# Opening of a two-layer kernel: order of the first loads, memsets and table load

## The chip, the cores and the metric

The kernel runs on one core of one Trainium2 chip. The metric is the device time of one execution in microseconds. The core has five engines that run side by side and meet only through semaphores: TensorE (PE, the matrix array; its weight loads are listed as PEld), VectorE (DVE), ScalarE (ACT), GpSimd (POOL) and SyncE (SP). ACT and SP also issue DMAs here, each on a queue of its own; the queue of SP is listed as q1, that of ACT as q10.

## The reference

Two transformer layers in fp32 on x of shape (4, 512, 256), each an attention and a mixture of experts, each with a layer norm ahead and a residual around it. Only the first attention, with latent keys and queries, is touched:

```python
x = x + _L0_attn_ref(_layernorm(x, axis=-1), ...)   # latent attention: this is where the change lies
x = x + _L0_ffn_ref(_layernorm(x, axis=-1), ...)    # 64 experts, top 8, and a shared one
x = x + _L1_attn_ref(_layernorm(x, axis=-1), ...)   # causal attention with linear biases
x = x + _L1_ffn_ref(_layernorm(x, axis=-1), ...)    # 8 experts, top 2, with a capacity

# _L0_attn_ref, 16 heads of 128, latent of 64 for keys and values, of 192 for queries
c_kv = _lin(hidden_states, W_DKV_w, W_DKV_b)
k = _lin(c_kv, W_UK_w, W_UK_b).reshape(b, s, H, D)
v = _lin(c_kv, W_UV_w, W_UV_b).reshape(b, s, H, D)
c_q = _lin(hidden_states, W_DQ_w, W_DQ_b)
q = _lin(c_q, W_UQ_w, W_UQ_b).reshape(b, s, H, D)
probs = softmax(einsum('bqhd,bkhd->bhqk', q, k) / sqrt(D))
output = _lin(einsum('bhqk,bkhd->bqhd', probs, v).reshape(b, s, H * D), W_O_w, W_O_b)
```

## The kernel before, in words

The program is a row of phases (`latent`, the experts of the first layer, the attention and the experts of the second, `combine`); between two phases all engines meet at a barrier. x stays in SBUF as 16 tiles of 128 tokens by 256, four tiles for each of the four batches.

Inside a phase each engine has its own instruction stream, written out by hand in one block per engine; an engine runs its stream in order, and a `wait_ge` holds everything behind it. A DMA that an engine issues is an instruction in that stream as well.

The phase `latent` opens like this.

- SP issues the load of x of batch 0, of the query weights `w_uq`, and of x of batches 1 to 3 (`load_x`, L316). Much later in its stream come the bias rows of the heads (`load_bias`, L323) and the clearing of a DRAM buffer from `zeros`.
- ACT issues seven small loads (L638: `w_dkv`, `w_dq` and five bias vectors, all counted on `small_loaded`), then `w_uk` (L639, needed with `w_uq` by the absorbed weights), `w_uv` (L640) and `w_o` (L641), which are needed by the jobs "values" and "bias" after the tenth head. Then it computes the standard deviations of batch 0 (`deviations`, L647, a square root, whose table is loaded just ahead of it).
- DVE starts with four memsets on `c_first` and `q_low`, then takes the statistics of batch 0 (L786, L789), waits for ACT's square root, inverts it (L794) and normalises four tiles into `xn` (L893).
- POOL makes two constants, the identity matrix, six memsets of rows of later operands, and last the memset of `zeros`.
- PE waits for the identity, the constants and the seven small loads, then works through the pieces of `prepare` for batch 0: TURN0 and TURN1 (transposes of `xn`, L452; ACT copies them to `xnT`, L656), LATENT (L468; ACT L662, DVE L803), ROWS (L457, L458; ACT L667), QUERY1 and QUERY2 (L468; ACT L672, L676). Each piece has its own PSUM bank. Then come the absorbed weights (`absorb`, L476 and L477, for four groups of four heads), KEYBIAS, and the loop over the pairs, two for each of 16 heads of each of four batches.

In the loop over heads, ACT's exponentials, POOL's scaling by the inverse sums, PE's transposes and DVE's splits alternate; side jobs (the pieces of `prepare` for the next batch, "values", "bias", the output projection) are put between heads. The statistics of batches 1 to 3 are taken by DVE in the first four rounds of that loop.

Of the kernel before, what the change touches and what calls it, by code (L numbers as in the profile page):

```python
# [18 lines left out]
F32 = mybir.dt.float32  # L19
F32R = mybir.dt.float32r  # L20
U32 = mybir.dt.uint32
ACT = mybir.ActivationFunctionType
AX = mybir.AxisListType

P = 128
B, S, D = 4, 512, 256
NT = B * S // P
# [4 lines left out]
H0, HD0, KV, QC = 16, 128, 64, 192  # L32
KA = KV + 1
SPLIT = 97
# [146 lines left out]
def latent(nc, x, ident, eps, psum, banks, dispatched, ins):  # L181
# [5 lines left out]
    with ExitStack() as ctx:  # L187
        sb = lambda n, s, d=F32: ctx.enter_context(nc.sbuf_tensor("l_" + n, s, d))
# [4 lines left out]
        HU = 2 * P  # L193
        HG0 = 4
        PIECES = 7
        scale_q = float(1.0 / np.sqrt(np.float32(HD0)))

        w_dkv, w_dq = sb("w_dkv", [P, DC, KV]), sb("w_dq", [P, DC, QC])
# [2 lines left out]
        w_uq, w_uk, w_uv = sb("w_uq", [P, H0, QC + 1]), sb("w_uk", [P, H0, KA]), sb("w_uv", [P, H0, KA])  # L201
        w_o = sb("w_o", [P, H0, D])

        stats, meanvar = sb("stats", [P, NT, 6]), sb("meanvar", [P, NT, 2])
        std, rstd = sb("std", [P, NT]), sb("rstd", [P, NT])
        xn, xnT = sb("xn", [P, QT, D]), sb("xnT", [P, DC, S])

        A1_hi, A2_hi, A2_lo = (sb(n, [P, H0, P], F32R) for n in ("A1_hi", "A2_hi", "A2_lo"))
# [5 lines left out]
        c_first, c_second = sb("c_first", [SPLIT, 2, S], F32R), sb("c_second", [P, 2, S], F32R)  # L214
# [3 lines left out]
        q_hi, q_low = sb("q_hi", [P, 2, S], F32R), sb("q_low", [SPLIT, 2, S], F32R)  # L218
# [5 lines left out]
        zeros = UT[:, 1, :, :].rearrange("p k n -> p (k n)")[:, 0:CT * D]  # L224
# [3 lines left out]
        small_loaded, uqk_loaded, uvo_loaded = sem("small_loaded"), sem("uqk_loaded"), sem("uvo_loaded")  # L228
        made, consts, rows_zeroed, rows_set, A_zeroed, c_zeroed = (
            sem(n) for n in ("made", "consts", "rows_zeroed", "rows_set", "A_zeroed", "c_zeroed"))  # L230
        stats_done, meanvar_done, std_done, rstd_done = (
            sem(n) for n in ("stats_done", "meanvar_done", "std_done", "rstd_done"))
        normed, side_made, side_hi, side_lo, copied = (
            sem(n) for n in ("normed", "side_made", "side_hi", "side_lo", "copied"))
        A_made, A_hi_done, A_lo_done, A_dup_done = (sem(n) for n in ("A_made", "A_hi_done", "A_lo_done", "A_dup_done"))
        q_made, q_hi_out, q_low_out, filled = sem("q_made"), sem("q_hi_out"), sem("q_low_out"), sem("filled")
# [5 lines left out]
        zero_set, cleared = sem("zero_set"), sem("cleared")  # L242
# [44 lines left out]

        TURN0, TURN1, LATENT, ROWS, QUERY1, QUERY2, KEYBIAS = range(PIECES)

# [20 lines left out]
        with nc.Block() as block:  # L310
            @block.sync
            def _(sp):
                xv = ins["hidden"].rearrange("b (t p) d -> p (b t) d", p=P)

                def load_x(b):
                    sp.dma_start(x[:, QT * b:QT * b + QT, :], xv[:, QT * b:QT * b + QT, :]).then_inc(x_loaded[b], 16)  # L316

                def load_bias(hh):
                    b, h = divmod(hh, H0)
                    if h == 0:  # L320
                        sp.wait_ge(side_lo, lo_count(numbers["prepare", b, KEYBIAS]))
                    for part, row in ((kb[0], KV), (kb[1], SPLIT - 1)):
                        sp.dma_start(q_low[row:row + 1, hh % 2, :].bitcast(F32), part[h:h + 1, b % 2, :].bitcast(F32)) \  # L323
                            .then_inc(bias_loaded[hh % 2], 16)

                load_x(0)
                sp.dma_start(w_uq[:, :, :], ins["w_uq"].rearrange("(h p) k -> p h k", p=P)).then_inc(uqk_loaded, 16)
                for b in range(1, B):
                    load_x(b)
                sp.wait_ge(filled, 1)  # L330
                for hh in range(2):
                    load_bias(hh)
                sp.wait_ge(zero_set, 1)
                for e in range(E1):
                    sp.dma_start(dispatched[e * CAP:(e + 1) * CAP, :].rearrange("(p r) d -> p (r d)", p=P),
                                 zeros).then_inc(cleared, 16)
                for hh in range(2, HEADS):
                    sp.wait_ge(scored, 2 * (hh - 2) + 2)
                    load_bias(hh)
                for loaded in bias_loaded:  # L340
                    sp.wait_ge(loaded, 32 * (HEADS // 2))
                sp.wait_ge(cleared, 16 * E1)

            @block.gpsimd
            def _(pool):
                pool.memset(ones_row[:, :], 1.0).then_inc(consts, 1)
                pool.memset(eps[:, :], EPS).then_inc(consts, 1)
                identity_matrix(pool, ident, made)
# [5 lines left out]
                pool.wait_ge(rows_zeroed, 1)  # L354
                pool.memset(cq2_ones[KV:KA, :, :].bitcast(F32), 1.0).then_inc(rows_set, 1)
                pool.memset(cq2_ones[SPLIT - 1:SPLIT, :, :].bitcast(F32), 1.0).then_inc(rows_set, 1)
                pool.wait_ge(rows_set, 2)
                pool.memset(zeros, 0.0).then_inc(zero_set, 1)

                def normalise(b):  # L360

# [41 lines left out]

                copy_latent(0)
                copy_query(0)
                pool.wait_ge(zero_set, 1)
                for g in range(H0 // HG0):
                    double(g)
                pool.wait_ge(A_hi_done, 13)
# [3 lines left out]
                for k in range(PAIRS):  # L413
                    scale(k + 1)
                    hh = k // 2
                    if k % 2 == 0 and hh > 0 and side_job(hh - 1) is not None:
                        kind, b, i = side_job(hh - 1)
# [16 lines left out]
            def _(pe):  # L434
# [138 lines left out]
                def mixes(k):  # L573
# [15 lines left out]
                                      start=False, stop=False)  # L589
                    m.then_inc(mixed, 1)  # L590

                pe.wait_ge(made, 2)
                pe.wait_ge(consts, 1)
                pe.wait_ge(small_loaded, 16 * 7)
                for i in range(KEYBIAS):
# [33 lines left out]
            def _(act):  # L629
# [7 lines left out]
                for to, of in small:  # L637
                    act.dma_start(to, of).then_inc(small_loaded, 16)  # L638
                act.dma_start(w_uk[:, :, :], ins["w_uk"].rearrange("(h p) k -> p h k", p=P)).then_inc(uqk_loaded, 16)  # L639
                act.dma_start(w_uv[:, :, :], ins["w_uv"].rearrange("(h p) k -> p h k", p=P)).then_inc(uvo_loaded, 16)  # L640
                act.dma_start(w_o[:, :, :], ins["w_o"].rearrange("(h p) k -> p h k", p=P)).then_inc(uvo_loaded, 16)  # L641

                def deviations(b, batches, n):

                    act.wait_ge(meanvar_done, QT * (b + batches))
                    at = slice(QT * b, QT * (b + batches))
                    act.activation(std[:, at], meanvar[:, at, 1], ACT.Sqrt, bias=eps[:, 0:1]).then_inc(std_done, 1)  # L647
# [90 lines left out]
                    act.copy(u_part[:, :], ps_u[KV:2 * KV, :]).then_inc(part_out, 1)  # L738

                act.wait_ge(consts, 2)  # L740
                deviations(0, 1, 0)
                act.wait_ge(small_loaded, 16 * 7)
                for i in range(KEYBIAS):
                    prepare(0, i, banks[2 + i])
                for g in range(H0 // HG0):
                    absorb(g)
# [26 lines left out]

            @block.vector
            def _(dve):
                dve.memset(c_first[KV:SPLIT, :, :].bitcast(F32), 0.0).then_inc(c_zeroed, 1)
                dve.wait_ge(c_zeroed, 1)
                dve.memset(c_first[KV:KA, :, :].bitcast(F32), 1.0)
                dve.memset(c_first[SPLIT - 1:SPLIT, :, :].bitcast(F32), 1.0)
                dve.memset(q_low[KV:SPLIT, :, :].bitcast(F32), 0.0).then_inc(filled, 1)  # L780

                def statistics(t0, t1):
                    for t in range(t0, t1):
# [108 lines left out]
                for t in range(QT):  # L892
                    dve.tensor_scalar(xn[:, t, :], x[:, t, :], meanvar[:, t, 0:1], rstd[:, t:t + 1],  # L893
                                      ALU.subtract, ALU.mult).then_inc(normed, 1)
                dve.wait_ge(small_loaded, 16 * 7)
                for i in range(KEYBIAS):
                    prepare(0, i, banks[2 + i])
# [1377 lines left out]
```

## Time and profile before

| | |
|---|---|
| median of 3 runs | 2141.64 us (2137.3 to 2145.08) |
| the profiled execution | 2136.82 us |
| its span | 2135.2 us |
| PE busy | 1769.1 us (83%) |
| DVE, ACT, POOL busy | 1116.2, 890.8, 717.7 us |
| mean granted clock of PE | 0.907 |

The profile is of one execution. The span runs from the first recorded instruction to the last; times of rows are microseconds from its start. A row of the timeline names start, duration, engine, line, operation, the tile that is written and those that are read, and in brackets how long the engine was idle ahead of it and what ended that. "ACTq" and "SPq" rows are the issue of a DMA by that engine, not its transfer.

### The profile page before, as it was taken

To read this page: it belongs to the slowest core of one execution; us is meant where nothing else is said; L and a number is where in the kernel's file an instruction comes from. 1 tells how busy PE (TensorE), PEld (TensorE's weight loads), DVE (VectorE), ACT (ScalarE), POOL (GpSimd) and SP (SyncE) were. 2 spreads that over 40 slices of the span, in tenths; PEclk is the share of its full clock that TensorE was granted. 3 is DMA by queue.
4 is the path that set the end of the run, shared out by engine and by line. 5 is a ranking of instruction groups with operands and counts; after the bars stand their busy time and mean duration, and the time that the engine had idled before them with its cause. 6 is when DMAs were issued, how large, how long until landed. Compare 5 with 4: busy or idle time off the path is not lost. (4 is left out here: it accounts for less than half of the span.)

```text
span 2135.2 us, 35578 instructions
## 1 busy us (share of the span) xinstructions
PE 1769.1 (83%) x11482; PEld 1462.2 (68%) x11482; DVE 1116.2 (52%) x2691; ACT 890.8 (42%) x1885; POOL 717.7 (34%) x667
## 2 busy tenths in 40 slices
PE   4899999999994599999999995588888740999990
PEld 2678788788874488888888884355555530899980
DVE  2776677777774334443444444376676540535432
ACT  2666676667661223332333221266576420222210
POOL 2444545445543234443444332000000115133326
PEclk8899999999995699999999998698998955999995
DMA  4200000000000222222222210000000013323304
GB/s 133 100 1 2 1 2 2 1 2 1 2 1 1 87 90 89 85 68 93 89 88 73 80 63 11 20 2 2 1 1 1 2 40 110 108 86 106 110 19 130
DMA packets 84126, 101.61 MB, mean 48 GB/s; under 512 B 16734, under 2 KB 60127, under 8 KB 83935
## 3 DMA queue, kind: packets, MB, share of 16 engines
q1 hardware_dynamic: 72477, 83.10, 12.2%
q0 software_dynamic: 4480, 13.64, 2.0%
q10 hardware_dynamic: 7044, 3.43, 0.6%
q8 instruction: 51, 0.84, 0.2%
q14 instruction: 74, 0.61, 0.1%
HBM read 82.55 MB, written 17.32 MB: 47 GB/s over the span
## 5 line engine op out<-in xcount | busy, mean ns | idle before, releaser
L401 POOL TENSOR_TENSOR l_probs<-l_probs,l_inverses 128x512 f32<-128x512 f32 x256 | 260.9, 1042 | 294.1 <-DVE l_inverses L875 294.1
L1323 POOL TENSOR_TENSOR scaled<-gate,weight 128x512 f32<-128x512 f32 x132 | 170.7, 1293 | 330.0 <-ACT gate L1277 330.0
L1356 DVE TENSOR_TENSOR hidden<-psum,scaled 128x512 f32<-128x512 f32 x132 | 91.3, 692 | 345.9 <-POOL scaled L1323 345.9
L1277 ACT ACTIVATE gate<-psum 128x512 f32<-128x512 f32 x132 | 79.0, 599 | 381.8 <-PE psum L1223 381.8
L862 DVE TENSOR_REDUCE l_neg_max<-psum 128x2 f32<-128x1024 f32 x128 | 156.5, 1222 | 81.3 <-PE psum L561 80.9
L1223 PE MATMUL psum<-xT_hi,w_hi 128*128 128x512 f32 x528 | 166.0, 396 | 13.6 <-POOL w_lo L1330 13.5
L721 ACT ACTIVATE l_probs<-psum,l_neg_max 128x512 f32<-128x512 f32 x256 | 175.2, 698 | 1.4 <-DVE l_neg_max L862 1.3
L730 ACT CAST l_probsT_hi<-psum 128x512 fp32r<-128x512 f32 x256 | 139.4, 596 | 74.1 <-PE psum L569 73.9
L868 DVE TENSOR_TENSOR l_probsT_lo<-psum,l_probsT_hi 128x512 fp32r<-128x512 f32 x256 | 163.6, 674 | 12.1 <-ACT l_probsT_hi L730 12.0
L1236 PE MATMUL psum<-w_hi,hidden_hi 128*128 128x256 f32 x528 | 151.7, 287 | 17.2 <-DVE hidden_lo L1361 14.0
L1223 PE MATMUL psum<-xT_lo,w_hi 128*128 128x512 f32 x528 | 164.0, 391 | 0.0
L1223 PE MATMUL psum<-xT_hi,w_lo 128*128 128x512 f32 x528 | 163.5, 391 | 0.0
L569 PE MATMUL psum<-ident,l_probs 128*128 128x128 f32 x1024 | 141.7, 279 | 13.1 <-POOL l_probs L401 12.7
L1236 PE MATMUL psum<-w_hi,hidden_lo 128*128 128x256 f32 x528 | 150.5, 285 | 0.0
L1236 PE MATMUL psum<-w_lo,hidden_hi 128*128 128x256 f32 x528 | 150.4, 285 | 0.0
L569 PEld LDWEIGHTS psum<-ident,l_probs 128*128 128x128 f32 x1024 | 121.8, 143 | 39.1 <-POOL l_probs L401 23.4
L1663 ACT ACTIVATE probs<-neg_scores,neg_max 128x512 f32<-128x512 f32 (+3 forms) x258 | 131.0, 556 | 38.4 <-DVE neg_max L1720 24.1
L583 PE MATMUL psum<-l_probsT_hi,l_c_parts 128*128 128x256 f32 x512 | 146.3, 306 | 0.2 <-DVE l_UT L886 0.2
L1595 PE MATMUL psum<-ident,probs 128*128 128x128 f32 x640 | 110.9, 299 | 32.4 <-DVE probsT L1728 26.5
L1595 PEld LDWEIGHTS psum<-ident,probs 128*128 128x128 f32 x640 | 77.4, 149 | 79.8 <-DVE probsT L1728 44.2
L1720 DVE CUSTOM_DVE_ANT_0 neg_scores<-psum,biases 128x512 f32<-128x512 f32 (+3 forms) x260 | 118.7, 489 | 19.4 <-ACT probs L1663 18.3
L1361 DVE TENSOR_TENSOR hidden_lo<-hidden,hidden_hi 128x512 fp32r<-128x512 f32 x132 | 120.2, 910 | 4.0 <-ACT hidden_hi L1283 3.9
(271 smaller groups left out, 4235.4 us busy)
## 6 DMA issues: line engine op xcount, KB each, us to landing
weight<-comb_dram SPq DMA_DIRECT2D x264, 128.0 KB, 2.8
w<-in_w SPq DMA_DIRECT2D x16, 1024.0 KB, 5.4
w_raw<-in_w_gu SPq DMA_DIRECT2D x33, 256.0 KB, 2.9
dispatched_dram<-l_UT SPq DMA_DIRECT2D x8, 640.0 KB, 6.1
rows<-dispatched_dram SPq DMA_DIRECT2D x8, 640.0 KB, 6.4
returned_dram<-outs POOLq DMA_DIRECT2D x8, 640.0 KB, 3.9
w_raw<-in_w_d SPq DMA_DIRECT2D x33, 128.0 KB, 2.9
x<-in_hidden SPq DMA_DIRECT2D x4, 512.0 KB, 10.9
```

The source lines that it names most:

```text
L401: pool.tensor_tensor(probs[:, q, :], probs[:, q, :], inverses[:, k % 4, i:i + 1].to_broadcast([P, S]), ALU.mult).then_inc(scaled, 1)
L569: m = pe.transpose(ps_t[i][:, c * P:(c + 1) * P], probs[:, 2 * (k % 2) + i, c * P:(c + 1) * P], ident[:, :])
L583: m = pe.matmul(to, c_parts[:, par, c, :], probsT_hi[:, i, c, :], start=(c == 0), stop=(c == QT - 1))
L721: m = act.activation(probs[:, q, :], ps_s[q], ACT.Exp, bias=neg_max[:, k % 4, i:i + 1], accum_out=sums[:, k % 4, i:i + 1])
L730: act.copy(probsT_hi[:, k % 2, :, i * P:(i + 1) * P], ps_t[i].rearrange("p (k n) -> p k n", k=QT)).then_inc(hi_done, 1)
L862: dve.tensor_reduce(neg_max[:, k % 4, :], two, AX.X, ALU.max, negate=True).then_inc(maxed, 1)
L868: dve.tensor_tensor(probsT_lo[:, k % 2, :, at], ps_t[i].rearrange("p (k n) -> p k n", k=QT), probsT_hi[:, k % 2, :, at].bitcast(F32), ALU. ...
L1223: m = pe.matmul(to, w[:, p, at:at + P], xs[:, c, b * S:(b + 1) * S], start=(w is w_hi and xs is xT_hi and c == 0), stop=(w is w_lo and c = ...
L1236: m = pe.matmul(ps_o[b % 2][:, q * D:(q + 1) * D], hs[:, u, q * P:(q + 1) * P], w[:, p, GU:GU + D], start=(first and q % 2 == 0 and j == 0 ...
L1323: pool.tensor_tensor(scaled[:, u, :], gate[:, u, :], weight[:, buffer, :], ALU.mult).then_inc(scaled_done, 1)
L1595: m = pe.transpose(ps_t[k % 2][:, j * P:(j + 1) * P], probs[:, k % 8, j * P:(j + 1) * P], ident[:, :])
L1663: act.activation(probs[:, k % 8, 0:keys(k)], neg_scores[:, k % 8, 0:keys(k)], ACT.Exp, bias=neg_max[:, i:i + 1], scale=-1.0).then_inc(expe ...
```

## The change

The query weights and x of batch 0 are loaded as before; the loads of x of batches 1 to 3 wait on SP until the first transposes of batch 0 are done. On ACT, a square root of one element per partition into a new tile `warm` comes ahead of the deviations, and the issues of `w_uv` and `w_o` move behind the two copies of the transposed x. On DVE, the four memsets move behind the normalisation. On POOL, the memset of `zeros` moves to the front, and the wait ahead of `double` counts the two copies instead. PE waits for `zeros` at its start; a loop of matmuls on `zeros` that could follow has a count of 0 (`WARM`), so it issues nothing.

```diff
+        WARM = 0
...
-        std, rstd = sb("std", [P, NT]), sb("rstd", [P, NT])
+        std, rstd, warm = sb("std", [P, NT]), sb("rstd", [P, NT]), sb("warm", [P, 1])
...
                 load_x(0)
                 sp.dma_start(w_uq[:, :, :], ins["w_uq"].rearrange("(h p) k -> p h k", p=P)).then_inc(uqk_loaded, 16)
+                sp.wait_ge(side_made, 1)
                 for b in range(1, B):
                     load_x(b)
...
             def _(pool):
+                pool.memset(zeros, 0.0).then_inc(zero_set, 1)
                 pool.memset(ones_row[:, :], 1.0).then_inc(consts, 1)
...
-                pool.wait_ge(rows_set, 2)
-                pool.memset(zeros, 0.0).then_inc(zero_set, 1)
...
                 copy_latent(0)
                 copy_query(0)
-                pool.wait_ge(zero_set, 1)
+                pool.wait_ge(copied, 2)
                 for g in range(H0 // HG0):
                     double(g)
...
+                pe.wait_ge(zero_set, 1)
                 pe.wait_ge(made, 2)
+                for _ in range(WARM):
+                    pe.matmul(banks[0], ident[:, :], zeros[:, 0:S], start=True, stop=True)
                 pe.wait_ge(consts, 1)
                 pe.wait_ge(small_loaded, 16 * 7)
...
                 act.dma_start(w_uk[:, :, :], ins["w_uk"].rearrange("(h p) k -> p h k", p=P)).then_inc(uqk_loaded, 16)
-                act.dma_start(w_uv[:, :, :], ins["w_uv"].rearrange("(h p) k -> p h k", p=P)).then_inc(uvo_loaded, 16)
-                act.dma_start(w_o[:, :, :], ins["w_o"].rearrange("(h p) k -> p h k", p=P)).then_inc(uvo_loaded, 16)
...
                 act.wait_ge(consts, 2)
+                act.activation(warm[:, :], eps[:, :], ACT.Sqrt)
                 deviations(0, 1, 0)
                 act.wait_ge(small_loaded, 16 * 7)
-                for i in range(KEYBIAS):
+                for i in (TURN0, TURN1):
+                    prepare(0, i, banks[2 + i])
+                act.dma_start(w_uv[:, :, :], ins["w_uv"].rearrange("(h p) k -> p h k", p=P)).then_inc(uvo_loaded, 16)
+                act.dma_start(w_o[:, :, :], ins["w_o"].rearrange("(h p) k -> p h k", p=P)).then_inc(uvo_loaded, 16)
+                for i in range(LATENT, KEYBIAS):
                     prepare(0, i, banks[2 + i])
...
             def _(dve):
-                dve.memset(c_first[KV:SPLIT, :, :].bitcast(F32), 0.0).then_inc(c_zeroed, 1)
-                dve.wait_ge(c_zeroed, 1)
-                dve.memset(c_first[KV:KA, :, :].bitcast(F32), 1.0)
-                dve.memset(c_first[SPLIT - 1:SPLIT, :, :].bitcast(F32), 1.0)
-                dve.memset(q_low[KV:SPLIT, :, :].bitcast(F32), 0.0).then_inc(filled, 1)
...
                     dve.tensor_scalar(xn[:, t, :], x[:, t, :], meanvar[:, t, 0:1], rstd[:, t:t + 1],
                                       ALU.subtract, ALU.mult).then_inc(normed, 1)
+                dve.memset(c_first[KV:SPLIT, :, :].bitcast(F32), 0.0).then_inc(c_zeroed, 1)
+                dve.wait_ge(c_zeroed, 1)
+                dve.memset(c_first[KV:KA, :, :].bitcast(F32), 1.0)
+                dve.memset(c_first[SPLIT - 1:SPLIT, :, :].bitcast(F32), 1.0)
+                dve.memset(q_low[KV:SPLIT, :, :].bitcast(F32), 0.0).then_inc(filled, 1)
                 dve.wait_ge(small_loaded, 16 * 7)
                 for i in range(KEYBIAS):
                     prepare(0, i, banks[2 + i])
```

## Rows read from the trace of the kernel before

**Rows 1.** Timeline of PE: start, duration, operation, idle before and its releaser.

```profile
20.34 1.94 PE L452 MATMUL psum<-ident,l_xn 128*128 128x128 f32 x8 [20.34 <-DVE l_xn L893]
22.96 3.54 PE L468 MATMUL psum<-l_xnT,l_w_dkv 128*64 128x512 f32 x4 [0.68 <-ACT l_xnT L656]
...
37.24 0.43 PE L476 MATMUL psum<-l_w_uk,l_w_uq 128*128 128x65 f32 x2
...
136.74 1.98 PE L468 MATMUL psum<-l_xnT,l_w_dq 128*128 128x512 f32 x4
```

**Rows 2.** Timeline of DVE in the opening, from its last memset.

```profile
4.72 0.91 DVE L780 MEMSET l_q_low<- 33x1024 f32 x1 [0.25 <-issue]
5.67 1.41 DVE L786 BATCH_NORM_STATS2 l_stats<-x 128x6 f32<-128x256 f32 x4
6.99 0.36 DVE L789 BATCH_NORM_AGGREGATE l_meanvar<-l_stats 128x2 f32<-128x6 f32 x4
...
27.34 0.74 DVE L803 SCALAR_TENSOR_TENSOR l_c_second<-psum,l_b_dkv_col,l_c_second 64x512 fp32r<-64x512 f32 x1 [6.49 <-ACT l_c_second L662]
```

**Rows 3.** Timeline of the opening: DMA issues of SP and ACT, ACT's own work.

```profile
0.94 0.45 SPq L316 DMA_DIRECT2D x<-in_hidden  x1
...
5.07 0.38 ACTq L639 DMA_DIRECT2D l_w_uk<-in_w_uk  x1
5.48 4.17 ACTq L640 DMA_DIRECT2D l_w_uv<-in_w_uv  x1
...
9.67 7.86 ACTq L641 DMA_DIRECT2D l_w_o<-in_w_o  x1
17.62 1.28 ACT L647 ACT_TABLE_LOAD   x1 [17.62 <-issue]
18.92 0.30 ACT L647 ACTIVATE l_std<-l_meanvar,eps 128x4 f32<-128x4 f32 x1
...
22.32 0.59 ACT L656 COPY l_xnT<-psum 128x512 f32<-128x512 f32 x1 [0.21 <-PE psum L452]
...
37.35 0.68 ACT L676 ACTIVATE l_cq<-psum,l_b_dq 64x512 fp32r<-64x512 f32 x1 [2.22 <-PE psum L468]
```

**Rows 4.** Windows: stretch, length, busy time (instructions) by engine, granted clock, DMA share, GB/s.

```profile
70.00:480.00 410.00, 395.26 (x2338) 326.60 (x2339) 298.96 (x496) 280.61 (x655) 206.66 (x206) 0.97 0.01 2
```

**Rows 5.** DMA issues of the opening: count, KB each, us from issue to landing.

```profile
x<-in_hidden SPq DMA_DIRECT2D x1, 512.0 KB, 4.5
...
l_w_uk<-in_w_uk ACTq DMA_DIRECT2D x1, 520.0 KB, 12.9
...
l_q_low<-l_kb_hi SPq DMA_DIRECT2D x4, 2.0 KB, 1.9
```

**Rows 6.** DMA queue of ACT, whole span: packets, MB, share of 16 engines.

```profile
q10 hardware_dynamic: 7044, 3.43, 0.6%
```

**Rows 7.** The same queue, from 0 to 9 us.

```profile
q10 hardware_dynamic: 862, 0.27, 12.8%
```

**Rows 8.** DMA queue of SP, from 0 to 5 us.

```profile
q1 hardware_dynamic: 680, 0.64, 40.9%
```

**Rows 9.** DMA queue of SP, from 4 to 5 us.

```profile
q1 hardware_dynamic: 379, 0.33, 98.5%
```

**Rows 10.** Windows of the opening: columns as in rows 4, granted clock third from the end.

```profile
26.00:29.50 3.50, 3.50 (x21) 2.67 (x21) 0.74 (x1) 0.68 (x1) 0.60 (x1) 1.00 0.00 0
30.00:36.00 6.00, 6.00 (x9) 2.19 (x9) 1.18 (x2) 1.06 (x2) 0.00 (x0) 0.50 0.00 0
37.00:46.00 9.00, 5.92 (x65) 5.54 (x64) 4.56 (x11) 7.32 (x13) 3.05 (x5) 1.00 0.01 2
47.00:60.00 13.00, 10.27 (x23) 6.17 (x23) 3.78 (x7) 3.82 (x8) 0.19 (x1) 0.50 0.35 139
```

**Rows 11.** Both DMA queues, from 5 to 6 us.

```profile
q1 hardware_dynamic: 418, 0.32, 107.9%
q10 hardware_dynamic: 11, 0.01, 2.7%
```

## Prediction

> **What bounds the kernel now.** The change touches only the opening of the first phase, so I read the engines in order of time there. The first matrix work is the transposes of the normalised x of batch 0, at 20.34 us, and the array has been idle from the start of the span until then [rows 1]. The row names the normalisation on VectorE as releaser, so I follow that back. VectorE had its statistics of batch 0 finished at 6.99 + 0.36 = 7.35 us [rows 2] and then waited for the standard deviation from ScalarE. ScalarE did not compute it until 18.92 us [rows 3], and the reader is to see why: not because data was missing, but because its own instruction stream was occupied with issuing DMAs. The issue of w_uk took 0.38 us, that of w_uv 4.17 us and that of w_o 7.86 us. Only at 9.67 + 7.86 = 17.53 us was ScalarE free; then came the table load (1.28 us) and the square root. So 12.03 us of two issues, for weights that nothing needs yet, stand on the path that starts the program.
>
> Does a shift of that start reach the end? After the opening the array is the bound: in the head loop it is busy 395.26 of 410 us [rows 4], and every later phase stands behind a barrier of all engines. A start that comes earlier by a certain time, with the same work and gaps behind it, ends earlier by that time.
>
> **What the change removes: two issues ahead of the square root.** The order on ScalarE becomes: small loads, w_uk, table load with the warming square root, deviations. The issue of w_uk ends at 5.07 + 0.38 = 5.45 us [rows 3]; the table is then loaded by 5.45 + 0.09 + 1.28 = 6.82 us (0.09 is what lay between the end of the w_o issue and the load before), and the added square root of one element per partition costs at most the 0.30 us of the real one: 7.1 us. That is before the statistics are in, so the added instruction costs nothing. Its cover ends if the statistics came before 7.1 us.
>
> **VectorE: four memsets moved behind the normalisation.** The last of them ended at 5.63 us, and the statistics began at 5.67 us [rows 2]. The x of batch 0 lands at 0.94 + 4.5 = 5.44 us [rows 5]. Without the memsets the statistics can start at about 5.48, so 0.19 us earlier: the mean and variance are done at 7.16, and the square root starts at about 7.2 us. From the start of the square root to the first transpose took 20.34 - 18.92 = 1.42 us. **The normalised x would let the array start at 8.62 us.** The memsets in their new place fill some 4.4 us (four of 0.91 and the gaps between) from about 9.1 to 13.5 us. VectorE's next work, the low part of the latent, was at 27.34 us [rows 2] and moves to about 17, so they stay hidden, with 3 us to spare.
>
> **GpSimd: the 1.2 us memset of zeros goes to the front.** It delays the constants and the identity by its length, to about 3 us, and the end of GpSimd's memsets is where it was, since the sum is the same. The array's new wait on it is over long before 8 us. The wait on two copies that replaces the one on zeros sits behind those same copies. Nothing is charged for either.
>
> **What is late next: the small loads.** The array and ScalarE wait for all seven small loads before the first transpose and the first copy. Their landing is in no row, because nothing had to wait for them. I bound it from the packets. The queue of ScalarE moved 7044 packets over the run [rows 6]. Three large weights have 2048 rows each, the small loads have 770 pieces by their shapes (256, 256, 1, 64, 128, 64, 1), and the 130 left over fit 16 for each of the eight DMAs that are spread over the DMA engines and one for each of the two of a single row. So the small loads hold 770 + 5 x 16 + 2 = 852 packets. By 9.0 us that queue had moved 862 [rows 7]: the small loads were through just before 9.0 us. From last packet to landing I take what x of batch 0 shows: its 512th packet went at about 5 - (680 - 512)/379 = 4.56 us [rows 8, 9], it landed at 5.44, so 0.9 us. **The small loads land at about 9.9 us**, later than the normalised x. Up to 9.0 us the queue of SP is filled as before, with x of batch 0 and w_uq; only the descriptors of the three further loads of x and of w_uv are no longer in line. So the lower bound of this term is that the small loads come sooner and the normalised x decides (8.62 us); the upper, that they finish as they did (9.9 us). I take 9.9, the row nearest to it, for the early stretch of both queues is the same work in the same order. **The gain is 20.34 - 9.9 = 10.4 us** (at the other end 11.7).
>
> **What the moved DMAs cost in their new place.** The three loads of x now wait for the first transposes on SP's queue; only they, and the bias rows much later, stand behind that wait. Their data is read by statistics inside the head loop. The issues of w_uv and w_o now stand in ScalarE's stream after its two copies of transposed x, the second of which ends at 22.91 - 10.4 = 12.5 us [rows 3]. Lower bound: 0.4 us each, as w_uk took with its queue short. Upper bound: 12.03 us again, which holds ScalarE until 24.5 us. What is queued behind is the copies of LATENT, ROWS, QUERY1 and QUERY2; the array does not wait for the first three of these until the absorbed weights, and QUERY2's copy was at 37.35 us [rows 3], so is due at 26.95. The three earlier copies need about 1.7 us, 24.5 + 1.7 = 26.2: even the upper bound fits. Should the hold last longer than before, each microsecond beyond about 25.2 shows in full. I charge 0. w_uk landed at 5.07 + 12.9 = 18.0 us before [rows 5]; the matmuls that read it were at 37.24 us [rows 1] and move to 26.8, so even its old landing is in time. w_uv and w_o are first used after the tenth head.
>
> **The array's clock.** Neither version warms the array. The granted clock reads 1.00 at the start, but LATENT's four matmuls, at 22.96 us, took 3.54 us together, and the same four-fold group of that line in the head loop took 1.98 us [rows 1]: the array began at the lower of its two levels (1.2 GHz), after 20 us of idling. Later rows show 0.50 for 30 to 36 us and for 47 to 60 us and 1.00 in between [rows 10]. After the change the array still begins after idling, and the order of its work and the gaps that follow the first transpose stay. I take 0 for the difference; what a change of level would cost is priced in rivals 2 and 3.
>
> **Weighed against the Trainium skill.** Between 5 and 6 us, with both queues supplied, SP's queue moved 418 packets and ScalarE's 11 [rows 11]. The Trainium skill, in "DMA: Bandwidth & Descriptors", section "Queues, rings and completion order", says that each DMA engine takes turns between the queues that have work. By that rule the small loads would be through by about 7 us and the normalised x would decide; in this one microsecond the trace speaks against it, though not in later ones.
>
> **Rivals.**
> 1. *The small loads are early.* In the stretch from 5 to 6 us ScalarE's queue may have been held by descriptors of the w_uv and x loads that are now gone. The last small load is issued by 5.07 us, and a bias row of 2 KB on a short queue landed 1.9 us after its issue [rows 5]: 7.0 us, less than 8.62. Gain 11.7, so 2129.9 us. Against it: the 11 packets came when w_uv was barely issued.
> 2. *The clock takes the gain back.* If the array stays at the lower level throughout the opening, the stretches at 26 to 29.5 and 37 to 46 us (3.50 + 5.92 us busy at 1.00) take up to 3.54/1.98 - 1 = 0.8 of themselves more, 7.5 us: 2131.2 + 7.5 = 2138.7 us. No difference to measure.
> 3. *Slower.* The same lower level goes on into the head loop, where the array is the bound: 0.8 us lost for each us. It turns the sign from 2138.7 when about 12 us of the loop run so (2148). At 20 us it gives 2138.7 + 16 = 2154.7 us. For it: the lower level came back several times in the opening. Against: the loop reads 0.97 over 410 us [rows 4], and nothing in its feeding is changed.
>
> **How the numbers follow.** The profiled execution took 2136.82 us, 1.62 more than its span, so the sum there is 2126.4 us. The median of the three runs is 2141.64, 4.8 above the profiled one; from it the forecast is **2131.2 us**. Chances: forecast 0.58, rival 1 0.22, rival 2 0.14, rival 3 0.06. A measurement of this kernel can tell about 0.3%, 6.4 us, from no change: faster 0.80, same 0.14, slower 0.06. The three runs lie within 7.8 us, so about 4 us either way belong to any single case; the range takes 2129.9 less 4 and rival 2: 2126 to 2138.5.
>
> **What would show it.** Right: the square root at about 7.2 us; the first transpose near 9.9 us with ScalarE and the array released by a small load; LATENT's matmuls some 10.4 us earlier; memsets on VectorE between 9 and 14 us with nobody waiting; the absorbed weights starting near 26.8 us. Wrong: the copies of LATENT to QUERY2 late behind an issue that lasts past 25 us; the first transpose at 8.6 us (rival 1); granted clock of 0.50 where the present rows read 1.00 (rivals 2 and 3).

## The result, and the profile of the changed kernel

The changed kernel takes 2130.3 us (median of 6 runs, 2123.01 to 2135.05); the kernel before took 2143.36 us beside it (6 runs, 2137.3 to 2145.7). The ratio is 0.994 [0.9919, 0.9961]: faster by 0.6%, which is 13.1 us by the medians. The profiled execution took 2128.9 us, with a span of 2127.3 us and a mean granted clock of 0.905, 7.9 us less than the one before (0.907). Busy time on the array is the same in both, 1769.1 us, so nothing was saved in work; it was saved in waiting. The views are read in the order in which the prediction went through them.

ScalarE's timeline of the changed kernel (start, duration, engine, line, operation, idle before and its releaser; ACTq rows are DMA issues):

```profile
5.07 0.38 ACTq L643 DMA_DIRECT2D l_w_uk<-in_w_uk  x1
5.48 1.28 ACT L743 ACT_TABLE_LOAD   x1 [5.48 <-issue]
6.77 0.20 ACT L743 ACTIVATE l_warm<-eps 128x1 f32<-128x1 f32 x1
6.99 0.30 ACT L649 ACTIVATE l_std<-l_meanvar,eps 128x4 f32<-128x4 f32 x1
10.68 0.59 ACT L658 COPY l_xnT<-psum 128x512 f32<-128x512 f32 x1 [3.39 <-PE psum L453]
...
11.48 0.43 ACTq L748 DMA_DIRECT2D l_w_uv<-in_w_uv  x1
11.95 4.08 ACTq L749 DMA_DIRECT2D l_w_o<-in_w_o  x1
16.07 0.68 ACT L664 ACTIVATE l_c_second<-psum,l_b_dkv_col 64x512 fp32r<-64x512 f32 x1 [4.01 <-PE psum L469]
...
26.24 0.68 ACT L678 ACTIVATE l_cq<-psum,l_b_dq 64x512 fp32r<-64x512 f32 x1 [1.98 <-PE psum L469]
```

The square root is at 6.99 us instead of 18.92 [rows 3]: ScalarE sits in no issue when the statistics are ready. The two issues now take 0.43 and 4.08 us, and the second ends at 16.03 us, just ahead of LATENT's copy at 16.07. QUERY2's copy is at 26.24 us instead of 37.35.

VectorE's timeline from the first statistics (the second fence is the part of the normalisation that runs at 8.3 us, taken alone), and the last row of GpSimd's timeline in the opening:

```profile
5.28 1.41 DVE L788 BATCH_NORM_STATS2 l_stats<-x 128x6 f32<-128x256 f32 x4 [5.28 <-DMA x<-in_hidden]
6.60 0.36 DVE L791 BATCH_NORM_AGGREGATE l_meanvar<-l_stats 128x2 f32<-128x6 f32 x4
7.32 0.18 DVE L796 RECIPROCAL l_rstd<-l_std 128x4 f32<-128x4 f32 x1 [0.36 <-ACT l_std L649]
7.54 2.15 DVE L895 TENSOR_SCALAR l_xn<-x,l_meanvar,l_rstd 128x256 f32<-128x256 f32 x4
9.96 0.91 DVE L897 MEMSET l_c_first<- 33x1024 f32 x1 [0.27 <-issue]
...
13.46 0.91 DVE L901 MEMSET l_q_low<- 33x1024 f32 x1 [0.25 <-issue]
16.88 0.74 DVE L805 SCALAR_TENSOR_TENSOR l_c_second<-psum,l_b_dkv_col,l_c_second 64x512 fp32r<-64x512 f32 x1 [2.50 <-ACT l_c_second L664]
```

```profile
7.93 1.12 DVE L895 TENSOR_SCALAR l_xn<-x,l_meanvar,l_rstd 128x256 f32<-128x256 f32 x1
```

```profile
7.91 0.99 POOL L359 MEMSET l_cq_ones<- 1x1024 f32 x1
```

The statistics start with the landing of x, 0.39 us earlier than behind the memsets [rows 2]. The memsets run from 9.96 to 14.37 us and nobody waits: the low part of the latent at 16.88 us is released by ScalarE, not by them. One of the four normalisations, however, takes 1.12 us, and it lies beside GpSimd's last memset.

The array's timeline:

```profile
9.50 1.94 PE L453 MATMUL psum<-ident,l_xn 128*128 128x128 f32 x8 [9.50 <-DVE l_xn L895]
12.11 3.29 PE L469 MATMUL psum<-l_xnT,l_w_dkv 128*64 128x512 f32 x4 [0.67 <-ACT l_xnT L658]
...
19.75 6.45 PE L469 MATMUL psum<-l_xnT,l_w_dq 128*128 128x512 f32 x8
26.13 0.44 PE L477 MATMUL psum<-l_w_uk,l_w_uq 128*128 128x65 f32 x2
```

The first transpose is 10.84 us earlier than before and the absorbed weights 11.1 us [rows 1]. Later the shift is smaller: 9.0 us at the first matmul on w_uv (162.5 before, 153.5 after) and still 9.0 at the end of the latent phase (642.7 and 633.7); 9.9 at the last matmul of the first experts (1292.6 and 1282.7), 5.5 at the first scores of the second attention (1373.8 and 1368.3), and 7.9 at the end. The end of the profiled pair therefore understates the opening.

The first 2.1 us go early in the head loop, and not to the clock. From the array's first row behind the absorbed weights to the first matmul on w_uv it is busy 104.3 us before (from 48.3 to 162.5) and 103.9 after (from 37.2 to 153.5), but the stretch is 116.3 us long instead of 114.2. Two rows of SP and of the array from it:

```profile
56.13 0.75 SPq L324 DMA_DIRECT2D l_q_low<-l_kb_lo  x1
59.13 0.66 PE L561 MATMUL psum<-l_c_second,l_q_hi 128*128 128x512 f32 x1 [2.97 <-issue]
```

Ahead of this matmul the array waits in the kernel for the bias rows of a head, and SP issues these rows behind the eight DMAs that clear the DRAM buffer. The row names no DMA as its releaser, so that the 2.97 us are a wait for the bias rows is read from the kernel's order and these times; no run shows it by itself. Before, the array had no such idle time there: it came to the same work slower, with a granted clock of 0.66 from 48.3 to 71.1 us against 0.80 from 37.2 to 60 us after.

The DMA queues of SP (q1) and ScalarE (q10) from 5 to 6 us: packets, MB, share of 16 engines; then the second alone from 0 to 9 us:

```profile
q1 hardware_dynamic: 425, 0.33, 109.2%
q10 hardware_dynamic: 5, 0.00, 1.2%
```

```profile
q10 hardware_dynamic: 864, 0.27, 12.8%
```

Both read as before [rows 7, 11]: ScalarE's queue is held back in that microsecond although the loads of x and w_uv are no longer queued. From 0 to 8.7 us and from 0 to 8.9 us the second queue reads:

```profile
q10 hardware_dynamic: 852, 0.26, 13.0%
```

```profile
q10 hardware_dynamic: 852, 0.26, 12.8%
```

It stands at 852 packets, which is the number that the prediction had worked out for the small loads: their last packet had gone by 8.7 us.

### The profile page after: what moved, and what is told of

The parts are those of the page before. It is cut to its first block and busy times, and to the rows that moved or that the text cites. A ratio compares the mean times of both kernels' runs of the same rounds, so it can differ in the third digit from the quotient of the medians.

```text
span 2127.3 us, 35578 instructions
## 1 busy us (share of the span) xinstructions
PE 1769.1 (83%) x11482; PEld 1463.8 (69%) x11482; DVE 1117.5 (53%) x2691; ACT 890.8 (42%) x1886; POOL 717.0 (34%) x667
## 3 DMA queue, kind: packets, MB, share of 16 engines
q1 hardware_dynamic: 72477, 83.10, 12.4%
## 5 line engine op out<-in xcount | busy, mean ns | idle before, releaser
L864 DVE TENSOR_REDUCE l_neg_max<-psum 128x2 f32<-128x1024 f32 x128 | 156.4, 1222 | 82.2 <-PE psum L562 81.8
```

The source lines that it names most:

```text
L864: dve.tensor_reduce(neg_max[:, k % 4, :], two, AX.X, ALU.max, negate=True).then_inc(maxed, 1)
```

## Experiments

**The moved issues alone.** The kernel before, with nothing changed but the place of the two issues:

```diff
-                act.dma_start(w_uv[...], ...)
-                act.dma_start(w_o[...], ...)
...
-                for i in range(KEYBIAS):
+                for i in (TURN0, TURN1):
+                    prepare(0, i, banks[2 + i])
+                act.dma_start(w_uv[...], ...)
+                act.dma_start(w_o[...], ...)
+                for i in range(LATENT, KEYBIAS):
                     prepare(0, i, banks[2 + i])
```

> The kernel before with one part of the change alone: the issues of w_uv and w_o move behind ScalarE's two copies of the transposed x. Theory (ScalarE's issues held up the square root, and the small loads come next): the square root at about 7.4 us (statistics after the memsets end at 7.35, table loaded from 5.5), the first transpose at 9.4 to 9.9 us, so nearly the whole 10.8 us of the shift that the changed kernel shows. Rival (holding back the three loads of x is what frees the queues for the small loads): the first transpose not before 11 us, with the square root early all the same.

Measured: 2131.03 us against 2140.1, ratio 0.9958 [0.9942, 0.9975]. The first transpose is at 10.15 us. ScalarE's timeline:

```profile
7.43 1.28 ACT L645 ACT_TABLE_LOAD   x1 [7.43 <-DVE l_meanvar L791]
8.73 0.30 ACT L645 ACTIVATE l_std<-l_meanvar,eps 128x4 f32<-128x4 f32 x1
...
12.55 5.00 ACTq L744 DMA_DIRECT2D l_w_o<-in_w_o  x1
17.59 0.68 ACT L660 ACTIVATE l_c_second<-psum,l_b_dkv_col 64x512 fp32r<-64x512 f32 x1 [4.88 <-issue]
```

This part alone brings the first transpose forward by 20.34 - 10.15 = 10.19 of the 10.84 us. The table load waits for the mean and variance, as the square root does that it belongs to, which puts the root 1.3 us later than I had expected. From the root to the first transpose it takes 10.15 - 8.73 = 1.42 us, as before. LATENT's copy is held by the issue here (its matmuls end at 12.77 + 3.41 = 16.18), and it costs nothing: the absorbed weights start 26.91 - 10.15 = 16.8 us behind the first transpose, against 16.6 in the changed kernel and 16.9 before, and no row of the array between LATENT and them has an idle time ahead of it.

**The issues put back.** The changed kernel, with the two issues again behind w_uk's:

```diff
                 act.dma_start(w_uk[...], ...)
+                act.dma_start(w_uv[...], ...)
+                act.dma_start(w_o[...], ...)
...
-                act.dma_start(w_uv[...], ...)
-                act.dma_start(w_o[...], ...)
                 for i in range(LATENT, KEYBIAS):
```

> The changed kernel with the two issues put back ahead of the square root, all else as changed. Theory: the gain goes for the most part. The w_o issue ended in the kernel before when the packets of w_uk had been taken; with the loads of x held back these go by about 12 us instead of 17, so the issue ends at about 12.5 us, the square root follows at once (the table is loaded behind the issues) and the first transpose is at about 15 to 16 us. If the length of an issue does not depend on what the queue drains: first transpose at 20.3 us as before. Rival (the loads of x were the cause): first transpose near 9.5 us.

Measured: 2134.87 us, ratio 0.9972 [0.9957, 0.9988]; the first transpose is at 15.93 us, 6.43 later than in the changed kernel. ScalarE's timeline:

```profile
5.47 4.21 ACTq L644 DMA_DIRECT2D l_w_uv<-in_w_uv  x1
9.70 3.38 ACTq L645 DMA_DIRECT2D l_w_o<-in_w_o  x1
13.11 1.28 ACT L745 ACT_TABLE_LOAD   x1 [13.11 <-issue]
```

Even the table is loaded only behind them, as the mechanism wants. The issue of w_o is 7.86 - 3.38 = 4.48 us shorter than before: the three loads of x, the only other transfers whose place changed, now wait. In the twelve profiles w_o's issue ends between 13.08 and 17.55 us, and ScalarE's queue has then moved 3096 to 3467 packets: that fits an issue that ends when its queue has drained far enough, and not after a time of its own. So the two parts of the change, the moved issues and the held loads of x, overlap: the moved issues take 10.19 us out of the kernel before, but putting them back costs only 6.43.

**The loads of x not held back.** The changed kernel without SP's wait:

```diff
-                sp.wait_ge(side_made, 1)
                 for b in range(1, B):
                     load_x(b)
```

> The changed kernel without SP's wait, so the three loads of x follow w_uq at once as before. Theory (the small loads' 852 packets end at about 8.9 us whatever follows w_uq): first transpose at 9.4 to 9.6 us, as changed. Rival (descriptors of the x loads hold up the small loads): first transpose 0.5 to 2 us later than in the changed kernel.

Measured in one run: 2126.76 us, the first transpose at 9.61 us, 869 packets on ScalarE's queue by 9 us. ScalarE's timeline:

```profile
12.01 5.49 ACTq L748 DMA_DIRECT2D l_w_o<-in_w_o  x1
17.55 0.68 ACT L663 ACTIVATE l_c_second<-psum,l_b_dkv_col 64x512 fp32r<-64x512 f32 x1 [5.37 <-issue]
```

Holding x back moves neither the first transpose nor the small loads. It shortens the issue of w_o in its new place from 5.49 to 4.08 us, which the cover takes: here LATENT's copy is late behind the issue, and the absorbed weights still start at 25.08 us, 15.5 behind the first transpose.

**The small loads taken out of the path.** The array and ScalarE wait for them only ahead of LATENT:

```diff
-                pe.wait_ge(small_loaded, 16 * 7)
                 for i in range(KEYBIAS):
+                    if i == LATENT:
+                        pe.wait_ge(small_loaded, 16 * 7)
                     prepare(0, i, banks[2 + i])
...
-                act.wait_ge(small_loaded, 16 * 7)
                 for i in (TURN0, TURN1):
...
+                act.wait_ge(small_loaded, 16 * 7)
                 for i in range(LATENT, KEYBIAS):
```

> The changed kernel with the waits of the array and of ScalarE for the seven small loads moved behind the transposes and their copies, ahead of LATENT, whose weights they bring. Theory (the small loads release the array at 9.50 us): the first transpose falls to the normalised x, the second tile of which ends at 9.05 us: 9.15 us. Rival (it is the normalised x already that releases the array): first transpose stays at 9.5 us.

Measured in one run: 2122.43 us. The array's timeline:

```profile
9.19 1.94 PE L453 MATMUL psum<-ident,l_xn 128*128 128x128 f32 x8 [9.19 <-DVE l_xn L896]
```

So at 9.50 us in the changed kernel it is a small load that releases the array, although the row names the normalisation; the difference is 0.31 us, and without that wait the normalised x decides, at 9.19 us. The long normalisation is here too (2.17 us for the four).

**GpSimd kept quiet during the normalisation.** The same, and GpSimd's three memsets of cq2_ones wait until VectorE is through:

```diff
+                pool.wait_ge(normed, QT)
                 pool.memset(cq2_ones[KV:SPLIT, :, :].bitcast(F32), 0.0).then_inc(rows_zeroed, 1)
```

> The changed kernel with the small loads waited for only ahead of LATENT, and with GpSimd's three memsets of rows of cq2_ones held back until the normalisation is done. In the changed kernel the second tile's normalisation took 1.12 us, from 7.93 to 9.05, beside a GpSimd memset from 7.91 to 8.90; the others took 0.40 to 0.47. Theory (that memset holds VectorE up): all four normalisations take about 0.41 us, the second ends at about 8.4 and the first transpose is at about 8.5 us. Rival (something else, such as the DMA writes into x, holds it up): one of the four still takes over 1 us and the first transpose stays near 9.2. Over the whole time neither shows: 0.7 to 1 us of 2130.

Measured: 2127.02 us against 2139.7, ratio 0.9941 [0.9918, 0.9964]. VectorE's, GpSimd's and the array's timelines:

```profile
7.70 1.38 DVE L897 TENSOR_SCALAR l_xn<-x,l_meanvar,l_rstd 128x256 f32<-128x256 f32 x4
...
9.14 0.95 POOL L357 MEMSET l_cq_ones<- 33x1024 f32 x1 [3.29 <-DVE l_xn L897]
...
8.58 1.94 PE L454 MATMUL psum<-ident,l_xn 128*128 128x128 f32 x8 [8.58 <-DVE l_xn L897]
```

The four normalisations take 1.38 us instead of 2.15, about 0.41 each, and the first transpose is at 8.58 us, close to the 8.62 that the prediction had worked out for the normalised x. So GpSimd's memsets were the cause, and it is the third of them that lies beside the long piece. The kernel without the warming square root, below, agrees: its normalisation starts at 9.14 us, behind GpSimd's last memset (8.86), and takes 1.38 us as well. In the whole time the further 0.9 us can't be told from the changed kernel's ratio.

**No warming square root.**

```diff
                 act.wait_ge(consts, 2)
-                act.activation(warm[:, :], eps[:, :], ACT.Sqrt)
                 deviations(0, 1, 0)
```

> The changed kernel without the warming square root. The run of the issues alone showed the table loaded only when the statistics were in. Theory: so it is here, table load from about 7.0 us, square root 1.3 us later than in the changed kernel (8.3 instead of 7.0), the normalised x about 8.9 to 10.3 us and the first transpose at about 9.75, 0.25 us later, because the small loads at 9.4 cover the rest. Rival (the table is loaded while the engine waits): square root at 7.0 as with it, no difference.

Measured in one run: 2130.88 us, the first transpose at 10.03 us. ScalarE's timeline:

```profile
7.30 1.28 ACT L649 ACT_TABLE_LOAD   x1 [7.30 <-DVE l_meanvar L790]
8.60 0.30 ACT L649 ACTIVATE l_std<-l_meanvar,eps 128x4 f32<-128x4 f32 x1
```

The table load again waits for the statistics, so one element per partition moves 1.28 us out of the path to the root. Of that, 10.03 - 9.50 = 0.53 us reaches the first transpose, and 0.25 of these are a later landing of x in this run (statistics at 5.53 instead of 5.28): the changed kernel loses the rest of its lead behind the root, to the small loads and the long normalisation.

**Warming the array.** The change carries a loop that would do this, with a count of 0. Three kernels raise it: to 7 in the changed kernel, to 6 and to 4 in the one with GpSimd quiet and the small loads off the path.

```diff
-        WARM = 0
+        WARM = 7
```

> The changed kernel with WARM at 7: seven matmuls of 128x512 on zeros keep the array at work from about 3 us to about 9 us, before the first transpose. Theory (the array begins at its lower level because it idled): the transposes take 0.13 us each instead of 0.24, LATENT's four matmuls about 2 us instead of 3.3, so LATENT ends about 2.5 us earlier, and the ratio falls by 0.001 against the changed kernel, which is less than the interval shows. Rival (what the array gains here the clock takes back in the next stretch): LATENT quicker, but the absorbed weights start as in the changed kernel, at 26.1 us, within 0.5.

> As the run before (small loads waited for ahead of LATENT, GpSimd quiet during the normalisation) and six matmuls on zeros ahead of the first transpose, from about 3 to 8 us. Theory: first transpose at 8.5 us, transposes in 1.1 us instead of 1.9, then LATENT is held by the small loads at 9.4 to 9.9 us or by ScalarE's copies at about 10.5, and its four matmuls take 2 us; the absorbed weights start 2 to 4 us before the changed kernel's 26.1. Rival (the clock falls back later by as much): absorbed weights near 25 us, the lower level longer in the stretch that follows.

> As the run with both small edits (small loads waited for ahead of LATENT, GpSimd quiet during the normalisation), with four matmuls on zeros instead of none. Six of them ended at about 10.4 us and seven at 12.3, later than the normalised x: each shows as two rows of about 0.85 us at the lower clock. Four should end at about 8.7 us, when the first transpose can start anyway. Theory (warming pays when it fits into the idle time): first transpose at 8.7 to 9.0 us in 1.1 us, LATENT in about 2 us, the absorbed weights 1 to 3 us ahead of the 24.6 us of the run without it. In the whole time 0.1%, not to be measured. Rival (warming costs later: the two longer warmed runs had ratios of 0.997 against 0.994): a ratio near 0.997 again, although the opening is quicker; then the loss lies in a later stage.

Measured: 7 gives 2134.84 us, ratio 0.9974 [0.9956, 0.9993]; 6 gives 2134.76 us, 0.997 [0.9953, 0.9987]; 4 gives 2132.38 us, 0.9955 [0.9939, 0.997]. With 7 the warming itself lasts until 12.4 us, and the first transpose is at 12.25 (I had expected it to be over at 9): each written matmul shows as two rows. The array's timeline with 4:

```profile
3.09 6.26 PE L597 MATMUL psum<-l_UT,ident 128*128 128x512 f32 x8 [3.09 <-POOL ident L89]
9.18 1.04 PE L454 MATMUL psum<-ident,l_xn 128*128 128x128 f32 x8
11.04 1.90 PE L470 MATMUL psum<-l_xnT,l_w_dkv 128*64 128x512 f32 x4 [0.82 <-ACT l_xnT L660]
...
16.66 3.84 PE L470 MATMUL psum<-l_xnT,l_w_dq 128*128 128x512 f32 x8
20.44 0.44 PE L478 MATMUL psum<-l_w_uk,l_w_uq 128*128 128x65 f32 x2
```

With 4, warming works where it stands: eight transposes in 1.04 instead of 1.94 us, LATENT in 1.90 instead of 3.29, the queries in 3.84 instead of 6.45, and the absorbed weights at 20.44 us instead of 24.58 with the same kernel unwarmed. These 4.1 us do not show in the whole time.

With 6 and 7 little or nothing is won even in the opening. The warming lasts longer than the idle time (first transpose at 10.34 and 12.25 us), and the absorbed weights start at 24.84 us with 6, against 24.58 in the same kernel unwarmed, and at 25.15 with 7, against 26.13. With 6 the queries read:

```profile
18.07 6.84 PE L470 MATMUL psum<-l_xnT,l_w_dq 128*128 128x512 f32 x8
```

Unwarmed they took 5.49 us. The granted clock is 0.64 from 19.7 to 26 us, against 0.75: the lower level came back in the stretch that follows, as the rival expected for this run had it.

**The changed kernel again,** beside the one with 4 and on the same chip:

> The changed kernel again, for a direct comparison on the same chip with the run above. Ten profiles so far differ by 80 to 91 us in one stage, from the last matmul on xT_hi of the first experts to the first scores of the second attention, while all other stages after the opening agree within about 3 us. Theory (that stage's granted clock varies by execution, not by kernel): first transpose at 9.5 us, absorbed weights at 25 to 26.2, ratio 0.993 to 0.996, and that stage anywhere from 80 to 91 us. Rival (the stage's length belongs to the kernel): 85.6 us again.

Measured: 2128.72 us against 2143.16, ratio 0.9947 [0.9927, 0.9966]; the warmed kernel stood at 2132.38 beside it. The first transpose is at 9.61 us, but the absorbed weights at 28.94: the rows between them ran at the speed of the lower level for longer (1.12 us for a group of ROWS that took 0.66 in the first profile, though the granted clock reads 1.00 from 15.3 to 26 us). From the first transpose to there took 19.3 us, against 16.6: the opening of one kernel can differ by 2.7 us between executions.

**Where the rest went.** Between the first experts' last matmul and the second attention's first scores lies a stretch that this change does not touch. It took 81.2 us in the profile of before and 85.6 in that of the changed kernel. The windows over it (stretch, length, busy time by engine, granted clock third from the end), of before, of the changed kernel and of the one with the issues put back:

```profile
1293.00:1374.00 81.00, 39.52 (x148) 25.10 (x147) 29.23 (x90) 11.85 (x24) 12.71 (x25) 0.75 0.07 20
```

```profile
1283.00:1369.00 86.00, 43.74 (x149) 28.16 (x147) 29.93 (x93) 11.84 (x24) 12.69 (x25) 0.68 0.07 19
```

```profile
1287.00:1378.00 91.00, 49.41 (x150) 30.75 (x148) 29.42 (x90) 11.84 (x24) 12.73 (x25) 0.60 0.06 18
```

The same instructions take the array 39.5, 43.7 and 49.4 us as the granted clock falls from 0.75 to 0.68 and 0.60; the other engines' work stays as it is. The changed kernel had 85.6 us there in one profile and 82.2 in the other, so it varies from execution to execution. In all profiles it lies between 80.0 and 91.0 us, wider than most edits here are worth. The three warmed profiles have 89.0, 89.1 and 90.6 us, but unwarmed ones have 88.6, 88.8 and 91.0 as well.

One profile a kernel can't tell whether warming makes this stretch slower. But the mean granted clock of every execution is on record, and it speaks for a price: it is 0.902 or less in 29 of the 33 executions of the three warmed kernels, and in 1 of the 46 of the other edited kernels. On one chip the kernel with 6 took 2134.76 us and the same kernel unwarmed 2127.02. The profile with 4 shows where its 4.1 us went: it still leads its unwarmed twin by 4.3 us at the end of the latent phase (627.9 and 632.2), by 1.8 at the last matmul of the first experts (1279.0 and 1280.8), and no longer at the second attention's first scores (1369.6 and 1369.4). So warming costs later at least about what it gains; why the clock falls then is not shown.

## Why the prediction held, and where it missed

**The mechanism.** That ScalarE's issues held the square root, and that the array's start passes on to the end, held: the issues alone give 10.19 us at the first transpose, and taken back they hold even the table load. The forecast of 2131.2 us is 0.9 above the measured median. That it came so close is in part luck: the gain is 13.1 us by the medians, 7.9 in the profiled pair and 10.84 at the first transpose, and single executions of the changed kernel lie 12 us apart. The premise behind it, the same gaps behind the start, did not quite hold: 2.1 us of the shift went in one wait of the head loop. The forecast gain of 10.4 us does lie within what the ratio allows: (1 - 0.9961) and (1 - 0.9919) of 2143.36 are 8.4 and 17.4 us.

**The square root and the statistics.** Forecast 7.2 us, measured 6.99; x landed 0.2 us sooner in this run. The table load and the warming root were over in time, as forecast.

**The small loads.** That they decide, and not the normalised x, held, and so did their count of 852 packets; their time was off. The step that was mis-sized is the time of the last packet: the prediction took 9.0 us, the end of the window that it read, but the packet had gone by 8.7 us (by 8.8 in the kernel before). The array started 0.8 us behind it, close to the 0.9 us that the prediction had taken from the x of batch 0. Hence 9.50 instead of 9.9, and a gain of 10.84 at the first transpose instead of 10.4.

**GpSimd: the step that failed.** "Nothing is charged for either" was asked of the order of GpSimd's own work, and not of who runs beside it. The normalisation moved from 19.46 us into the time of GpSimd's memsets, and one of its four pieces took 1.12 us instead of about 0.41. The normalised x would so have allowed 9.19 us, not 8.62. It stayed hidden behind the small loads by 0.31 us; had rival 1 come true, its 11.7 us would have been 11.15. The Trainium skill, in "GPSIMD Engine Reference", section "Specifications", says that GpSimd shares its SBUF interfaces with VectorE and that they contend for some forms of VectorE's instructions. That they contend agrees with the trace: 2.15 us for the four with the memset beside them, 1.38 without. Before, with GpSimd's memsets long over, the four took 1.38 us too. Not every overlap costs as much. The piece just ahead of the long one began beside the end of the memset before (6.91 to 7.85 us) and took 0.47 us. A piece of the statistics, some of which stand beside GpSimd's memsets in both, takes 397 to 428 ns, from first to last, in the profile of before and in that with GpSimd kept quiet. No run here shows which overlaps cost and which do not.

**The rivals.** Rival 1 did not come: 5 packets of ScalarE's queue went from 5 to 6 us with w_uv and the loads of x out of line, so it was not these that held it. With it falls, for this stretch, what the prediction had drawn from the rule of turns in the Trainium skill ("DMA: Bandwidth & Descriptors", section "Queues, rings and completion order"): the measurement decides, and the small loads were through by 8.7 us, not by about 7. Rival 2 did not come in the opening: LATENT took 3.29 us, not more than before, and the absorbed weights shifted by the same 11 us. What it described, lower clock taking gain back, happened elsewhere: 4.4 us in the stretch behind the first experts, which varies from execution to execution. In the repeat of the changed kernel a part of it did come in the opening, 2.7 us between the first transpose and the absorbed weights. Rival 3 did not come either; the head loop reads 0.96 from 60 to 470 us, beside 0.97 before [rows 4].

**The moved DMAs.** Charged 0, bounds 0.4 each and 12.03 together; measured 0.43 + 4.08 us. Two experiments drove the issue beyond LATENT's matmuls without a later start of the absorbed weights, so the cover is real, up to an end at 17.55 us; the upper bound of 24.5 us was not put to the test. The Trainium skill, in "DMA: Bandwidth & Descriptors", section "Issuing engines are not separate DMA queues", calls the time in which an engine initiates a DMA usually small beside the DMA itself. For w_o it is 4.08 of 14.2 us to landing here, and was 7.86 of 16.7 us before: the measurement decides, and such an issue has to be placed like work.

**A slip of words.** LATENT's "four matmuls" are two as written, each with two rows. The prices were taken from rows, so no term changes.

## What to carry to other kernels

Read the DMA issues on an engine's timeline as work of that engine: w_o's held ScalarE for 2.96 to 7.86 us by what its queue had still to move, and whatever the engine computes next waits with it. So large loads that nothing needs yet belong behind the first link of the path. An engine that starts earlier also meets what comes next earlier: here the array ran into a wait that it had not had. Before moving work to an earlier time, look at what the other engines do at that time, and not only at what it waits for. Compare openings by the starts of named instructions; at the end of a 2.1 ms kernel a stretch that varies by 11 us hides what 4 us did. And judge warming of the array by the whole kernel, for its gain in the opening did not last to the end here.

## What the runs showed of the hardware that was not expected

- The length of one and the same issue, w_o's 2048 KB, lay between 2.96 and 7.86 us in the twelve profiles, by its place and by what else was loading; w_uv's was 0.38 to 4.21 us.
- An automatic table load waits for the operands of the activation it stands before: 7.30 and 7.43 us, right behind the mean and variance. An activation that needs only a constant brought it to 5.48 us.
- A GpSimd memset of 1x1024 that began just ahead of a VectorE normalisation of 128x256 stretched it from 0.41 to 1.12 us.
- One stretch of the same instructions took 80.0 to 91.0 us in the twelve profiles, with a granted clock of 0.77 where it took 80.2 and of 0.60 where it took 91.0.
- With the array warmed in the opening, the mean granted clock of the whole execution was 0.902 or less in 29 of 33 executions; in those of the other edited kernels, in 1 of 46.
